# Third attention in units of two heads and two batches, with split queries and output products

**Trace summary.** One profiled execution on the slowest core, in us unless ns is written; L12 is line 12 of the kernel. 1 busy time (PEld: TensorE's weight loads), 2 busy tenths in 40 slices (PEclk: granted clock), 3 DMA queues, 4 the chain that ended last, 5 costly groups with the idle time before them and its releaser, 6 DMA issues. The chain is left out here.

```text
span 1871.1 us, 37318 instructions
## 1 busy us (share of the span) xinstructions
PE 1460.8 (78%) x10610; PEld 1312.9 (70%) x10611; DVE 1160.7 (62%) x3689; ACT 820.0 (44%) x2528; POOL 764.2 (41%) x757
## 2 busy tenths in 40 slices
PE   6472278993667649999999999999995898456394
PEld 5352258992556649999999999999994787234394
DVE  5544183444877357787778787778775555764344
ACT  4251025552222136666666666666662232313252
POOL 3133603441000535454746474746454455020442
PEclk9685589996676779999999999999997899666697
DMA  9200102223031120000000000000001222500223
GB/s 234 13 15 24 54 3 67 62 63 108 1 113 46 39 97 13 1 12 1 24 1 23 1 21 5 17 0 11 1 12 34 65 71 66 180 19 4 67 62 117
DMA packets 94154, 82.79 MB, mean 44 GB/s; under 512 B 17076, under 2 KB 81047, under 8 KB 93927
## 3 DMA queue, kind: packets, MB, share of 16 engines
q1 hardware_dynamic: 74952, 52.24, 10.6%
q0 software_dynamic: 11936, 24.55, 4.0%
q10 hardware_dynamic: 7168, 4.86, 1.0%
HBM read 51.93 MB, written 31.25 MB: 44 GB/s over the span
## 5 line engine op out<-in xcount | busy, mean ns | idle before, releaser
L1985 POOL TENSOR_TENSOR paired_rows<-paired_rows,rinv 128x1024 f32<-128x1024 f32 x128 | 242.3, 1893 | 287.6 <-DVE rinv L2268 284.4
L2259 DVE TENSOR_TENSOR probs_turned_lo<-psum_banks,probs_turned_hi 128x512 fp32r<-128x512 f32 x256 | 175.5, 685 | 101.5 <-ACT probs_turned_hi L2133 91.3
L2151 ACT ACTIVATE paired_rows<-psum_banks,neg_max 128x256 f32<-128x256 f32 x512 | 237.5, 490 | 0.2
L2032 PE MATMUL psum_banks<-y_turned_parts,queries_hi 128*128 128x256 f32 x1024 | 200.3, 293 | 3.0 <-DVEq L1886 3.0
L2067 PE MATMUL psum_banks<-probs_turned_hi,y_rows 128*128 128x512 f32 x512 | 191.8, 415 | 0.4 <-issue 0.4
L2133 ACT CAST probs_turned_hi<-psum_banks 128x512 fp32r<-128x512 f32 x256 | 151.1, 590 | 57.3 <-PE psum_banks L2016 54.8
L2273 DVE TENSOR_REDUCE neg_max<-psum_banks 128x4 f32<-128x1024 f32 x128 | 156.3, 1221 | 7.4 <-PE psum_banks L2032 3.5
L2032 PEld LDWEIGHTS psum_banks<-y_turned_parts,queries_hi 128*128 128x128 f32 x1024 | 158.3, 191 | 3.5 <-issue 3.5
L2016 PE MATMUL psum_banks<-ident,paired_rows 128*128 128x128 f32 x1024 | 154.6, 274 | 7.5 <-DVEq L1886 4.4
L2133 ACT CAST queries_hi<-psum_banks 128x512 fp32r<-128x512 f32 x128 | 75.0, 586 | 172.9 <-PE psum_banks L2055 168.0
L2032 PE MATMUL psum_banks<-y_turned_parts,queries_lo 128*128 128x256 f32 x512 | 144.8, 283 | 0.0
(11 more groups left out here) (691 smaller groups left out, 3332.9 us busy)
## 6 DMA issues: line engine op xcount, KB each, us to landing
paired_rows<-expert_rows SPq DMA_DIRECT2D x16, 512.0 KB, 6.0
tile_rows<-rows_by_expert SPq DMA_DIRECT2D x110, 64.5 KB
tile_rows<-rows_by_expert_first SPq DMA_DIRECT2D x71, 64.5 KB
expert_w_b<-in_L_ffn_w_dram SPq DMA_DIRECT2D x2, 2048.0 KB, 12.6
tile_rows<-expert_rows SPq DMA_DIRECT2D x8, 512.0 KB
x_rows<-in_x_dram SPq DMA_DIRECT2D x8, 256.0 KB, 5.3
normed_rows_dram<-paired_rows SPq DMA_DIRECT2D x1, 2048.0 KB, 8.7
expert_w_a<-in_L_ffn_gate_up_w_dram SPq DMA_DIRECT2D x1, 2048.0 KB, 9.9
```

Source lines behind the costliest of these rows:

```text
L1985: ins = pool.tensor_tensor(probs[:, p, :, :], probs[:, p, :, :], rinv[:, p, :].unsqueeze(2).to_broadcast([P, 4, 256]), ALU.mult)
L2032: ins = pe.matmul(bank[S_BANKS[par] + h // 2][:, (h % 2) * 256:(h % 2 + 1) * 256], queries[q][:, h, :], yparts[:, 2 * s2 + y, :], start=(k ...
L2151: ins = act.activation(probs[:, par, h, :], bank[S_BANKS[par] + h // 2][:, (h % 2) * 256:(h % 2 + 1) * 256], ACT.Exp, bias=nmax[:, par, h: ...
L2259: ins = dve.tensor_tensor(lo, bank[bank_][:, :], hi.bitcast(F32), ALU.subtract)
```

**Timings so far.**

| what | value |
|---|---|
| median of three runs | 1881.49 us (1872.49 to 1882.92) |
| profiled execution, own time | 1872.9 us |
| its span | 1871.1 us |
| TensorE busy | 1460.8 us (78%) |
| VectorE busy | 1160.7 us (62%) |
| ScalarE busy | 820.0 us (44%) |
| GpSimd busy | 764.2 us (41%) |

**Computes.**

```python
xn = _layernorm(x, ln1_w, ln1_b)
latn = _layernorm(latents, ln2_w, ln2_b)
q = latn @ Wq
k, v = jnp.split(jnp.concatenate([xn, latn], axis=1) @ Wkv, 2, axis=-1)
q, k, v = (heads(q), heads(k), heads(v))
scale = 1.0 / np.sqrt(np.sqrt(DIM_HEAD))
weight = jax.nn.softmax(jnp.einsum('bhld,bhnd->bhln', q * scale, k * scale))
out = jnp.einsum('bhln,bhnd->bhld', weight, v)
return out.transpose(0, 2, 1, 3).reshape(b, l, INNER) @ Wo
...
x = x + _L0_xattn_ref(...); x = x + _L0_ffn_ref(...)
x = x + _L1_xattn_ref(...); x = x + _L1_ffn_ref(...)
x = x + _L2_xattn_ref(ctx_1024, x normed, ...); x = x + _L2_ffn_ref(...)
x = x + _L3_xattn_ref(...); x = x + _L3_ffn_ref(...)
```

**Patch.** In the third attention a unit is now two heads of two batches, and eight units make one pair of batches. Queries and output are made from high and low parts in three products of 256 columns; the output comes out turned, gathers in a bank over eight units, and is turned back by two transposes. Mixed rows are therefore kept in two parts (ScalarE, then VectorE), and VectorE's part stands ahead of its maximum. The turned rows of keys and latents (`ycopy`) are made once in eight units, in the queries' bank. The head weights are split into parts at the start of the second layer's experts. The turned context, whose place the parts take, is stored to DRAM ahead and read back in the third layer's experts. In the first attention the loops of TensorE and ScalarE are written out, the weights are turned among the last counts, and ScalarE alone copies them out.

```diff
+        WEIGHT_ORDER = [16, 17, 18] + list(range(16))
+        WEIGHT_BANK = [0, 1, 2, 0, 1, 2] + [2 + k % 2 for k in range(1, TURNED - 5)]
...
+                        for k in range(first, last):
+                            i = WEIGHT_ORDER[k]
+                            if WEIGHT_BANK[k] in WEIGHT_BANK[:k]:
+                                pe.wait_ge(banks_kept.sem, k - WEIGHT_BANK[:k][::-1].index(WEIGHT_BANK[k]))
...
+                            ins.then_inc(banks_turned.sem, 1)
+
+                    for i in range(TURNS):
                         weave(body(w, i, SS[w], T[w]) for w in range(W))
-                        for w in range(W):
-                            pe.wait_ge(SS[w].dve.sem, SS[w].DVE.at(i, "logits_kept"))
-                            count_group(pe, T[w]["B"], [hot[:, k, w * G:(w + 1) * G, :] for k in range(2)]).then_inc(first_places.sem, 1)
-                    pe.wait_ge(first_places_read.sem, (TURNS + 1) * W)
+                        if i < TURNS - 1:
+                            for w in range(1, W):
+                                counted(i, w)
                     pe.wait_ge(weights_b.sem, weights_b.value)
                     pe.wait_ge(loaded.sem, loaded.value)
-                    for i in range(TURNED):
...
-                    pe.wait_ge(banks_kept_dve.sem, 8)
+                    turn_weights(0, 1)
+                    placed_last(0)
+                    turn_weights(1, 2)
+                    counted(TURNS - 1, 1)
+                    turn_weights(2, 4)
+                    counted(TURNS - 1, 2)
+                    turn_weights(4, 6)
+                    placed_last(1)
+                    turn_weights(6, 8)
+                    counted(TURNS - 1, 3)
+                    turn_weights(8, TURNED)
                     pe.wait_ge(rows_loaded.sem, rows_loaded.value)
+                    pe.wait_ge(banks_kept.sem, TURNED)
+                    placed_last(W - 1)
...
+            return nc.alloc_sbuf_tensor_at(name, [P, HEADS, P], F32R, offset=at)
+        wqk_parts = [part_at("wqk_hi", MASK_AT), part_at("wqk_lo", SETA2_AT + WORDS * HEAD_PART)]
+        wvo_parts = [part_at("wvo_hi", CTT_AT), part_at("wvo_lo", SETA2_AT)]
+        HEAD_PARTS = ((wqk, wqk_parts), (wvo, wvo_parts))
...
                         load_b2(act)
+                    if fixed:
+                        for whole, parts in HEAD_PARTS:
+                            for n in range(QUARTERS):
+                                own = slice(n * HEADS // QUARTERS, (n + 1) * HEADS // QUARTERS)
+                                act.copy(parts[0][:, own, :], whole[:, own, :]).then_inc(parts_hi.sem, 1)
                     run(act, step)
...
                         if fixed and exists(k):
+                            if k < QUARTERS * len(HEAD_PARTS):
+                                whole, parts = HEAD_PARTS[k // QUARTERS]
+                                n = k % QUARTERS
+                                own = slice(n * HEADS // QUARTERS, (n + 1) * HEADS // QUARTERS)
+                                dve.wait_ge(parts_hi.sem, k + 1)
+                                dve.tensor_tensor(parts[1][:, own, :], whole[:, own, :], parts[0][:, own, :].bitcast(F32), ALU.subtract)
...
-                yrows = sb_in(ph, "y_rows", [P, 4, 2 * P], F32R)
-                yparts = sb_in(ph, "y_turned_parts", [P, 4, 2 * P], F32R)
+                ycopy = sb_in(ph, "y_turned_copy", [P, 4, P])
+                yrows = sb_in(ph, "y_rows", [P, 4, 4 * P], F32R)
+                yparts = nc.alloc_sbuf_tensor_at("y_turned_parts", [P, 4, 4 * P], F32R, offset=CTT_AT + WORDS * HEAD_PART)
...
-                queries = [sb_in(ph, f"queries_{n}", [P, 4, P], F32R) for n in ("hi", "lo")]
-                mixed = carve(flat(XN[:, :, :]), 2048, [P, 2 * 4, P]).rearrange("p (s h) q -> p s h q", s=2)
+                queries = [sb_in(ph, f"queries_{n}", [P, 2, 2, P], F32R) for n in ("hi", "lo")]
+                mixed = [nc.alloc_sbuf_tensor_at(f"mixed_{n}", [P, 2, 4 * P], F32R, offset=PAIRED_AT + WORDS * at_) for n, at_ in (("hi", 2048), ("lo", 3072))]
+                out_sums = carve(flat(Y1[:, :, :]), 20 * P + 2 * G * (P + 1), [P, 2 * P])
...
-                ACs = Steps(act_done, ["probs_hi_0", "queries_hi", "probs_hi_1", "exp"])
-                D = Steps(dve_done, ["probs_lo_0", "inverse", "max", "queries_lo", "probs_lo_1", "mixed_kept"])
+                ACs = Steps(act_done, ["probs_hi_0", "mixed_hi", "queries_hi", "probs_hi_1", "exp"])
+                D = Steps(dve_done, ["probs_lo_0", "inverse", "mixed_kept", "max", "queries_lo", "probs_lo_1"])
...
 
                 def place_of(i, c):
-                    b = i * G + c // 4
-                    return b, c // 4 % 2, c % 4, i * CYCLE + c
+                    p = i * 2 + c // 8
+                    return p, c // 8 % 2, c % 8, i * CYCLE + c
...
-                        pool.tensor_copy(yparts[:, 2 * s, :], y)
-                        pool.tensor_copy(flat(ycopy[:, :, :]), y)
+                    def copy(p, s, half):
+
+                        def own(parts):
+                            return parts.rearrange("p (r h q) -> p r h q", r=2, h=2)[:, :, half, :]
+                        y = KVT[:, bass.ds(p * 2, 2), half * P:(half + 1) * P]
+                        hi, lo = yparts[:, 2 * s, :], yparts[:, 2 * s + 1, :]
+                        pool.tensor_copy(own(hi), y)
+                        pool.tensor_copy(own(flat(ycopy[:, :, :])), y)
                         pool.drain()
-                        pool.tensor_tensor(yparts[:, 2 * s + 1, :], y, yparts[:, 2 * s, :].bitcast(F32), ALU.subtract).then_inc(pool_done.sem, 1)
+                        pool.tensor_tensor(own(lo), y, own(hi.bitcast(F32)), ALU.subtract).then_inc(pool_done.sem, 1)
...
-                            pe.wait_ge(pool_done.sem, b2 + (pool_done.value + 1))
-                        for h in range(4):
-                            for k, (q, y) in enumerate(PARTS):
-                                ins = pe.matmul(bank[S_BANKS[par] + h // 2][:, (h % 2) * 256:(h % 2 + 1) * 256], queries[q][:, h, :], yparts[:, 2 * s2 + y, :],
-                                                start=(k == 0), stop=(k == 2))
+                        for r in range(2):
+                            for h in range(2):
+                                for k, (q, y) in enumerate(PARTS):
+                                    ins = pe.matmul(bank[S_BANKS[par] + r][:, h * 256:(h + 1) * 256], queries[q][:, h, r, :], yparts[:, 2 * s2 + y, r * 256:(r + 1) * 256],
+                                                    start=(k == 0), stop=(k == 2))
                     signal(pe, PEs, pe_done, "scores", ins)
 
-                    if u == 2 and there(m + 2):
-
-                        if not (isinstance(b, int) and b < 1):
-                            pe.wait_ge(y_added.sem, b + y_added.value)
-                        for k in range(2):
-                            ins = pe.transpose(bank[Y_BANK][:, k * P:(k + 1) * P], ycopy[:, k, :], ident[:, :])
...
+                    if c in (4, 15) and sums_there(i, c - 1):
+                        pe.wait_ge(sums_added.sem, i * 2 + (0 if c == 4 else 1))
                     ins = None
                     if there(m + 3):
-                        for h in range(4):
-                            ins = pe.matmul(bank[Q_BANK][:, h * P:(h + 1) * P], wqk[:, 4 * u3 + h, :], flat(KVT[:, bass.ds(b3, 1), P:2 * P]), start=True, stop=True)
+                        if u3 == 0:
+                            pe.wait_ge(pool_done.sem, p3 * 2 + (pool_done.value + 2))
...
+                        for h in range(2):
+                            for k, (w, y) in enumerate(PARTS):
+                                latents_of = yparts[:, 2 * s3 + y, :].rearrange("p (r h q) -> p r h q", r=2, h=2)[:, :, 1, :]
+                                ins = pe.matmul(bank[Q_BANK][:, h * 256:(h + 1) * 256].rearrange("p (r q) -> p r q", r=2), wqk_parts[w][:, 2 * u3 + h, :], latents_of,
+                                                start=(k == 0), stop=(k == 2))
                     signal(pe, PEs, pe_done, "queries", ins)
 
                     if there(m):
...
                     ins = None
                     if there(m - 1):
-                        pe.wait_ge(dve_done.sem, at(D, m - 1, "mixed_kept"))
-                        for k in range(2):
-                            for n, (y, p) in enumerate(PARTS):
-                                ins = pe.matmul(bank[Z_BANK][:, :], yrows[:, 2 * s1 + y, k * P:(k + 1) * P], probsT[p][:, (u + 1) % 2, k, :],
-                                                start=(k == 0 and n == 0), stop=(k == 1 and n == 2))
+                        pe.wait_ge(dve_done.sem, at(D, m, "mixed_kept"))
+                        for r in range(2):
+                            for k in range(2):
+                                for n, (y, x) in enumerate(PARTS):
```

(130 more changed lines are left out.)

100 lines of the change are left out of this document (64 added, 36 removed).

**Outcome.** Run time went up by 1.9%.

The change made the kernel slower: 1913.90 us (1905.71 to 1928.48) against 1881.08 us, ratio 1.0194 with a 95% interval of 1.0163 to 1.0225. That is 33 us more; 17 us less had been forecast.

The account below looks back on a forecast made before the run. TensorE set the third attention's pace, with VectorE to become the limit at about 5.3 us per unit. The terms -47 + 40 - 14 + 4 = -17 us gave 1864 us, range 1828 to 1896.

Parts of the forecast that it names:

- The bottleneck: Third attention: TensorE sets the pace, busy 723.41 of 740 us; after the change VectorE becomes the limit.
- The saving in a plain unit: Third attention: shorter query and output products leave TensorE about 5.05 us, VectorE about 5.3 us; some 0.37 us won per step.
- this saving was taken for all 128 units, 47 us: Third attention: 0.37 us won in each of 128 units, 47 us less in all.
- The wait for the bank: Third attention, once in eight units: queries wait until VectorE has kept the turned rows; 16 x 2.5 = 40 us more.
- The first attention: First attention: turning weights early, without VectorE, hides part of VectorE's 17.66 us idle time; 14 us less.
- The other side: Third attention: new VectorE and ScalarE order lengthens ordinary units to 5.6 us, bank wait stays: 1895 us; slower overall 0.22.
- The 4 us that were forecast for splitting the head weights: Splitting the head weights into parts costs an estimated 4 us more.

**Why the prediction was wrong.**

The forecast was 1864 us, a gain of 17; the kernel took 1913.9 us instead of 1881.1. The main cause of the loss is that once in eight units of the third attention, in the seventh, TensorE waits for the bank of the queries, the part of its result memory that they are written to, and that its clock then drops to half. With ScalarE and VectorE only told to empty that bank first, and all the work left in place, the kernel took 1875.6 us instead of 1913.9.

- **The bottleneck.** That TensorE sets the pace of the third attention was right: it was idle for 7 of 727 us before, and plain units do get shorter when its work does.
- **The saving in a plain unit was right in size, but by luck.** The forecast had 0.37 us per unit, with VectorE as the new limit at 5.3 us. Plain units went from 5.48 to 5.13 us, 0.35 less, and TensorE is still the limit: its 256-column products follow each other without a gap, while VectorE is idle for 1.50 us between two units' work. The 0.37 us also mixes two things: 5.3 us is about that far below the mean unit of some 5.7 us, in which side work is counted, but only 0.18 us below the plain unit of 5.48, which would have given 23 us in all.
- **The step that failed first: this saving was taken for all 128 units, 47 us.** The loop as a whole grew by 35 us. Of that, 38.7 us are the wait and 17 us the clock, so all the rest came to 35 - 38.7 - 17 = -21 us, not -47. Where products that nobody reads filled the wait, the loop took 744 us at a granted clock of 1.00, and 744 - 727 - 38.7 gives -22. Plain units are too few: 38 of 125 units lasted less than 5.2 us. The sixth unit of eight turns the new rows and, in a part of the rounds, waits up to 0.6 us for GpSimd's low parts; others wait for VectorE's remainders (6.8 us in all, 2.8 before), and the sums have to be turned back. With the bank emptied first, sixteen units in a row still take 91.9 us against 92.4 before (medians by place added up).
- **The wait for the bank was right: 40 us were forecast, 38.7 us came.** The order of VectorE's instructions showed it before the run: remainder, inverse, mixed remainder, maximum, and only then the rows for which the queries wait.
- **The second step that failed, a term that was missing: the clock.** The sum took the wait for idle time alone. In 11 of 15 cases the granted clock fell to 0.5 behind it, 1.2 instead of 2.4 GHz, and the unit took 1.5 us more. With the wait filled by products that nobody reads, the wait still there, the kernel took 1896.8 us: 17 us come from the clock. The Trainium skill, page "TensorE: Matmul & The Clock Gate", Part 1, says that a gate sets the array's clock by how busy the array was just before; this trace agrees, with 1.00 ahead of the gap and 0.52 from 0.8 us behind it, on a fully busy array.
- **The first attention was right in size.** 14 us were forecast; this part alone brought the kernel to 0.9941 (0.9918 to 0.9965) of its time, 11 us. Why it won is not shown: VectorE's wait of 17.66 us for the turned weights is gone, but ScalarE, which now copies them alone, has waits of 3.8 to 8.0 us in its place.
- **The other side.** The forecast's strongest way to a slower kernel was that plain units lengthen to 5.6 us. They did not; the time was lost in the seventh units.

Added up: 38.7 + 17 - 21 = 35 us in the loop and -11 us in the first attention make 24 of the 33 us. The trace has about 6 us more at the start and end of the third attention. The 4 us that were forecast for splitting the head weights fit the traces: from the last product of the second attention to the first of the third, 109.8 and 111.6 us passed in the two traces without the split, and 113.7 to 115.8 in the five with it. Behind the third attention, where the turned context is read back, it was 162.9 and 163.5 against 164.5 to 168.2 us. No run isolates these two, and with them the sum is a few us above the 33; that remainder stays open.

Why one late read stops everything: in the traced seventh unit that began at 1025.83 us, TensorE could have gone on with the next turning and the mixed rows, as VectorE had emptied the turning's bank by 1027.9 us and that of the mixed rows by 1028.6, but they stand behind the queries in its program. The Trainium skill, page "PSUM — Partial Sum Buffer", section "Engine vs sequencer instructions", says that matmuls start and complete in program order; the trace shows the same, as no product of TensorE starts between the last of the scores at 1027.67 us and the queries at 1030.33.

**What to carry to other kernels.**

When a buffer gets a second use, look at who empties it and what that engine does first: the position in its order is the price, and here moving that one read ahead of other work on two engines was worth 38 us. Price a wait of TensorE with its clock behind it, not only by its length: here 38.7 us of waiting cost 17 us more. And multiply a saving per unit only by the units that it holds for, and take it from a unit of the same kind: here 38 of 125 units were plain.

**What the hardware showed that was not expected.**

A stop of 2.4 us in the products (2.6 us in the weight loads) of a loop that keeps TensorE busy otherwise was followed by a half clock in 11 of 15 cases, and in 12 of 15 in each of two other kernels with the same late read (one with the first attention as before, one with the context stored twice); stops of 0.6 to 0.8 us in the same place by none, and filling the stop with products that nobody reads won back 17 us. The copies of the first attention's weights on ScalarE, written out in a line, waited 3.8 to 8.0 us each in part of that stretch, released remotely or by nothing that the profile shows, much as VectorE's had before; what they waited for was not tested.
